# Reading the table places of 32 blocks at once, with x for the residual in 16 pieces

### What does this kernel compute?

```python
sums = jax.ops.segment_sum(edge_attr, src, num_segments=n)          # 100000 x 64 -> 6250 x 64
counts = jax.ops.segment_sum(jnp.ones((edge_attr.shape[0],)), src, num_segments=n)
edge_attr_agg = sums / jnp.maximum(counts, 1.0)[:, None]
combined = jnp.concatenate([x, edge_attr_agg, u_expanded], axis=1)  # 256 + 64 + 128
h = jax.nn.relu(combined @ W1 + b1)                                 # 512
return h @ W2 + b2                                                  # 256
# and outside: layernorm(x + that)
```

### Which lines change?

TensorE goes in turns of 32 blocks and reads 32 registers at the head of each, 8 turns and a rest of 2 blocks; the other engines keep turns of 16. x for the residual is loaded in 16 pieces, one in each of all 16 turns of the DMA queue, in place of 10 pieces in turns 1 to 10; the layers' weights are loaded after the fourth turn and no longer after the first.

```diff
+ADD_BODY = 2 * BODY
-X_PIECES = 10
+X_PIECES = 16
-X_PARTS = 5
+X_PARTS = 4
+ADD_TURNS = SUPER_PAIRS * 2 // ADD_BODY
...
-            super_turn(0)
-            sp.dma_start(w1e_raw, w1[DIM:DIM + FEAT, :]).then_inc(s_w2, 16)
-            sp.dma_start(w2_raw.rearrange("p (k n) -> p k n", n=DIM), w2.rearrange("(k p) n -> p k n", p=P)
-                         ).then_inc(s_w2, 16)
             for k in range(X_PARTS):
-                with sp.Fori(1 + k * X_PART, 1 + (k + 1) * X_PART) as m:
+                with sp.Fori(k * X_PART, (k + 1) * X_PART) as m:
                     super_turn(m)
                     for lo, hi in ((0, XPART), (XPART, NP)):
-                        sp.dma_start(xs[lo:hi, bass.ds(m * X_PIECE - X_PIECE, X_PIECE)],
-                                     x_v[lo:hi, bass.ds(m * X_PIECE - X_PIECE, X_PIECE)]).then_inc(s_xs[k], 16)
-            with sp.Fori(X_PIECES + 1, SUP_TURNS) as m:
-                super_turn(m)
+                        sp.dma_start(xs[lo:hi, bass.ds(m * X_PIECE, X_PIECE)],
+                                     x_v[lo:hi, bass.ds(m * X_PIECE, X_PIECE)]).then_inc(s_xs[k], 16)
+                if k == 0:
+                    sp.dma_start(w1e_raw, w1[DIM:DIM + FEAT, :]).then_inc(s_w2, 16)
+                    sp.dma_start(w2_raw.rearrange("p (k n) -> p k n", n=DIM), w2.rearrange("(k p) n -> p k n", p=P)
+                                 ).then_inc(s_w2, 16)
             super_turn(SUP_TURNS, SUPER_PAIRS - SUP_TURNS * PAIR_BUFS)
...
-            table_regs = [pe.alloc_register(f"table_reg{k}") for k in range(BODY)]
+            table_regs = [pe.alloc_register(f"table_reg{k}") for k in range(ADD_BODY)]
...
-            def super_turn(m, count=BODY):
-                pe.load(table_regs[0:count], where_row[0:1, bass.ds(m * BODY, count)])
+            def super_turn(m, count=ADD_BODY):
+                pe.load(table_regs[0:count], where_row[0:1, bass.ds(m * ADD_BODY, count)])
...
-                    pe.wait_ge(s_hot_d, m * BODY + (k + 1))
+                    pe.wait_ge(s_hot_d, m * ADD_BODY + (k + 1))
                     if k % 2 == 0:
-                        pe.wait_ge(s_hot_a, m * PAIR_BUFS + (k // 2 + 1))
+                        pe.wait_ge(s_hot_a, m * (ADD_BODY // 2) + (k // 2 + 1))
...
-                                                        sup[k][:, r, part * PLANE:part * PLANE + ROW],
+                                                        sup[k % BODY][:, r, part * PLANE:part * PLANE + ROW],
...
-            with pe.Fori(0, SUP_TURNS) as m:
+            with pe.Fori(0, ADD_TURNS) as m:
                 super_turn(m)
-            super_turn(SUP_TURNS, 2 * SUPER_PAIRS - SUP_TURNS * BODY)
+            super_turn(ADD_TURNS, 2 * SUPER_PAIRS - ADD_TURNS * ADD_BODY)
```

More of the change, by code:

```diff
@@ L91 @@
 LOOK = (BATCHES - SOON) // 2
-X_PIECES = 10
+X_PIECES = 16
 X_PIECE = COLS * DIM // X_PIECES
-X_PARTS = 5
+X_PARTS = 4
 X_PART = X_PIECES // X_PARTS
 B2_AHEAD = 3
-assert X_PIECES < SUP_TURNS
+ADD_TURNS = SUPER_PAIRS * 2 // ADD_BODY
+assert X_PIECES == SUP_TURNS and X_PIECE * X_PIECES == COLS * DIM
 STEPS = COLS // 2
```

### What did one profiled run look like?

The page is one execution under the profiler, slowest core; times in us unless marked ns, Lnnn a source line. Parts: engine busy times, 40 slices in busy tenths (PEclk is TensorE's granted clock), DMA queues, the critical chain, the costliest instruction groups (busy, mean ns, idle before and its releaser), DMA issues.

```text
span 882.0 us, 32606 instructions
## 1 busy us (share of the span) xinstructions
PE 790.4 (90%) x11466; PEld 732.3 (83%) x11467; DVE 710.0 (80%) x2328; ACT 492.7 (56%) x998; POOL 440.5 (50%) x429
## 2 busy tenths in 40 slices
PE   5678999999999999999999768898988887999996
PEld 3467888988898988988999668898988887999995
DVE  8499977988888888888888088888889887577785
ACT  1134556656665566655665545555555553678775
POOL 3055567877777777777777220000001000587883
PEclk9879999999999999999999999999999999799999
DMA  8244587677766776667764289899997781011111
GB/s 194 65 157 135 171 178 218 203 211 217 229 206 204 216 230 215 212 195 218 229 183 170 78 287 272 281 284 276 280 275 236 223 244 32 13 60 48 59 55 63
DMA packets 170992, 161.40 MB, mean 183 GB/s; under 512 B 111654, under 2 KB 151705, under 8 KB 170830
## 3 DMA queue, kind: packets, MB, share of 16 engines
q1 hardware_dynamic: 152398, 102.18, 42.1%
q0 software_dynamic: 18560, 58.82, 19.4%
HBM read 95.32 MB, written 65.63 MB: 182 GB/s over the span
## 4 chain that ended last, share of the span: by engine, by line
PE 60%; DVE 10%; DMA 10%; POOL 9%; issue 6%; ACT 3%; SPq 1%; DVEq 0%; ACTq 0%; POOLq 0%
PE ps L840 21%; PE ps L785 16%; PE ps L892 8%; POOL sorted_rows L530 6%; PE ps L717 6%; DMA sorted_rows<-payload,idx 6%; PE ps L876 5%; DVE onehot L1135 3%; POOL sorted_rows L536 2%; DVE perm L1045 2%; ACT payload L586 2%; DMA where_d<-where 1%; PE ps L734 1%; DVE pre L1030 1%; DVE picked L1033 1%
## 5 line engine op out<-in xcount | busy, mean ns | idle before, releaser
L530 POOL DMA_INDIRECT sorted_rows<-payload,idx x264 | 296.7, 1124 | 146.5 <-issue 55.2
L785 PE MATMUL ps<-attr_buf,perm 128*128 128x198 bf16 x3168 | 311.7, 256 | 20.7 <-DVE perm L1045 12.2
L785 PEld LDWEIGHTS ps<-attr_buf,perm 128*128 128x128 bf16 x3168 | 290.1, 97 | 38.9 <-issue 21.1
L586 ACT CAST payload<-ps 128x792 bf16<-128x792 f32 x264 | 213.7, 828 | 190.6 <-PE ps L785 163.3
L1045 DVE TENSOR_SCALAR perm<-place_of,pos 128x470 bf16<-128x470 int16 x792 | 239.4, 362 | 18.6 <-PE ps L785 16.8
L1135 DVE TENSOR_SCALAR onehot<-node_of,sup 128x256 bf16<-128x256 int16 x903 | 197.0, 290 | 58.7 <-PE ps L840 27.1
L840 PE MATMUL ps<-sup,onehot 128*128 128x65 bf16 x6192 | 200.7, 194 | 34.6 <-DVE onehot L1135 27.3
L840 PEld LDWEIGHTS ps<-sup,onehot 128*128 128x128 bf16 x6192 | 198.2, 98 | 37.3 <-issue 37.3
L642 ACT ACTIVATE apart<-node_of,sup 128x256 bf16<-128x256 int16 x129 | 65.5, 508 | 110.3 <-PE ps L840 106.1
L565 POOL TENSOR_TENSOR h_low<-pre,h_high 128x500 fp32r<-128x500 f32 x50 | 62.2, 1263 | 113.8 <-ACT pre L666 113.8
L717 PE MATMUL ps<-xt,w1x 128*128 128x125 f32 x800 | 100.3, 279 | 4.7 <-ACT xt L591 4.7
(11 more groups left out here) (144 smaller groups left out, 691.7 us busy)
## 6 DMA issues: line engine op xcount, KB each, us to landing
sup<-sorted_rows SPq DMA_DIRECT2D x129, 396.0 KB, 4.1
attr_buf<-in_edge_attr SPq DMA_DIRECT2D x43, 576.0 KB
xs<-in_x SPq DMA_DIRECT2D x10, 560.0 KB
out<-z SPq DMA_DIRECT2D x25, 224.0 KB
x_stage<-in_x SPq DMA_DIRECT2D x47, 112.0 KB
sorted_rows<-payload,idx POOLq DMA_INDIRECT x264
pre<-jump_d SPq DMA_DIRECT2D x1, 1560.0 KB, 10.5
pre<-first_d SPq DMA_DIRECT2D x1, 780.0 KB, 7.3
```

The source lines that it names most:

```text
L530: pool.indirect_dma_start(out=sorted_rows, out_offset=bass.IndirectOffsetOnAxis(ap=idx[:, n:n + 1], axis=0), in_=payload[s][:, :], in_offs ...
L586: nc.scalar.copy(payload[s][:, :].rearrange("p (r w) -> p r w", w=PART), slots_p[s % PSUM_BUFS]).then_inc(s_pay, 1)
L785: last = nc.tensor.matmul(slot_p[s % PSUM_BUFS][r].rearrange("p (h f) -> p h f", f=PLANE), places, parts[:, :, s * BT + t, :, 1], start=(t ...
```

### How long did it take before?

| | |
|---|---|
| median time of 3 runs | 879.44 us (877.54 to 882.0) |
| the profiled execution | 883.84 us, its span 882.0 us |
| TensorE busy | 790.4 us (90% of the span) |
| VectorE busy | 710.0 us (80%) |
| chain that ended last, by engine | PE 60%, DVE 10%, DMA 10%, POOL 9%, issue 6% |
| matmuls of the adding stage | from 509.5 to 741.3 us |
| one of its turns, start to start | 13.87 us (558.46 to 572.34) |

### What happened to the run time?

The kernel now needs 4.9% more time.

The changed kernel took 922.79 us (median of 10 runs, 916.0 to 929.85), the kernel before 879.59 us (10 runs, 875.53 to 882.41). The ratio is 1.0487, with a 95% interval of 1.0457 to 1.0518: about 43 us slower.

A forecast was written before the change was run, and what follows sets the result against it. The prediction took TensorE to bound the adding stage, with VectorE close behind. From 879.4 us it took 7.5 us for fewer reads and added 3.4 us for first code fetches: 875.3 us, range 868 to 884 us.

The forecast's parts named there:

- 7.5 us won by fewer reads: Adding stage, between TensorE's turns: 8 of 16 gaps removed, 12.6 us, the other 8 lengthened by 5.1 us in all.
- TensorE sets the pace in this stage, VectorE follows: Adding stage: 16 blocks take 12.30 us on TensorE, 12.21 us on VectorE, which waits for TensorE 1.66 to 1.71 us.
- The gap between turns is the read of the registers: Between adding turns: TensorE's 1.57 to 1.62 us standstill was put down to reading the table places.
- A read of 32 takes about 1.74 us, at 40 ns a register: Head of a long turn: slope of 555 ns for 14 registers, lengthening each of 8 remaining gaps by 0.63 us.
- The longer body stays loaded after its first pass: TensorE's adding loop: extra code fetches were charged only in the first pass, since later turns before showed none.
- The first pass costs 3.4 us more: First adding turn: waits of 1.90 and 1.48 us, read as first code fetches; twice the body adds two more.
- The moves of x and the weights cost nothing: Adding stage: moving the weights' casts and additions to x priced together at zero, with no new DMA wait expected.
- The strongest way to slower: Adding loop no longer loaded: four 1.7 us waits in seven later turns, 48 us, about 923 us; any slowdown over 0.5%: 0.16.

### Why was the prediction wrong?

The forecast was 875.3 us, from 7.5 us won by fewer reads and 3.4 us lost to first fetches of code. The kernel took 922.79 us against 879.59. The main cause is that the code of the loop of 32 blocks, about 6.4 packets of 16 KB, does not stay loaded in TensorE. The profile's queue of program code (q8) moved 47 packets in place of 16. In the fourth, sixth and eighth turn the code is fetched again, nine packets each time, with a wait of 8.1 to 9.1 us at the head of the turn and stops of 0.15 to 2.1 us within it, and the clock falls after such waits. With the long turns alone, and the transfers ordered as before, the kernel took 931.14 us; with the new order of transfers alone 883.73 us, beside 880.09 us; with the long turns but code of 5.9 packets, a twelfth of the matmuls left out, there was no refetch, no such wait, and 874.80 us. With the left-out matmuls put back at 35 ns each, 18 us, that would be at most about 893 us, an estimate: about 30 or more of the 43 us are the refetch, with the clock that falls with it. The rest would be lost even with the code loaded, mostly to the clock, which falls after the wait for the longer read too.

In the profiled executions TensorE's adding grew by 44.4 us, idle and busy. They come apart like this, by the idle times ahead of its matmuls (a head is the start of a turn; 3.05 us is the wait at the head of a turn without a fetch):

| part | us |
|---|---|
| refetch: heads 8.13 + 9.06 + 8.59 less 3 x 3.05 | +16.6 |
| refetch: stops within those three turns | +10.25 |
| lower clock: matmuls busy 218.5 against 200.7 | +17.8 |
| fewer but longer reads: heads 3.07 + 2.57 + 3.05 + 3.06 + 3 x 3.05 = 20.9 against 23.9 | -3.0 |
| stops for code within the first turn: 5.83 against 1.90 + 1.48 | +2.45 |
| waits for VectorE beside the casts of the weights: 3.37 in the second turn against 1.80 in the first | +1.6 |
| additions of b2 beside the comparisons, no longer a wait of 1.58 | -1.6 |
| wait ahead of the first matmul | +0.3 |

Point by point:

- TensorE sets the pace in this stage, VectorE follows. Right: VectorE's comparisons took 197.0 us in both kernels, and their idle time grew from 58.7 to 103.2 us, most of it spent waiting for TensorE.
- The gap between turns is the read of the registers. Right: in a kernel with short turns that reads 32 and uses 16 a turn waits 2.67 us in place of 1.57.
- A read of 32 takes about 1.74 us, at 40 ns a register. This term was mis-sized. It took 2.14 us, 64 ns for each register above the 16th, and the undisturbed waits were 3.05 us, nearly twice 1.57. Two short waits became one almost as long as both, and the heads without a fetch won 3.0 us, not 7.5. The three reads do not lie on one line: 40 ns a register from 2 to 16, 64 ns from 16 to 32. Of the wait of 3.05 us, 0.38 us is more than the 2.67 us that the same read costs a short turn; no run shows from what.
- The clock, which the prediction left out: a second step that failed. At waits of 1.57 us the granted clock stayed at 1.00 (2.4 GHz); after waits of 2.67 us it was often 0.50 (1.2 GHz) for some us. A kernel with short code whose turns read 32 registers and use 16 took 911.90 us beside 881.41: 15 heads longer by 1.1 us each make 16.5 us, and the matmuls were busy 15.8 us more (216.5 against 200.7). The fetch brings the clock down as well: with two reads of 16 in the long turn in place of one of 32, the kernel took 920.62 us and the matmuls were still busy for 216.5 us. So the 17.8 us of the table cannot be split between the two causes, and 15.8 us for each must not be added up. In the changed kernel the fifth and seventh turn, without a fetch and after waits of 3.05 and 3.06 us, took 26.84 and 25.85 us of matmuls in place of 24.6. Seven such turns lose 9 to 16 us, an estimate, and the heads win 3.0 us: by this the change makes the kernel slower even with its code loaded. That was not measured with all its matmuls.
- The longer body stays loaded after its first pass. This is the main step that failed: it was fetched again in three of the seven later turns, 26.9 us of waits and stops. It rested on the loop of 3.2 packets, which shows no fetch after its first pass, and was carried over to a loop twice as long with no row to bear it.
- The first pass costs 3.4 us more. Nearly right: its stops for code grew by 2.45 us, from 3.38 to 5.83. The third wait of the first turn before, 1.80 us for VectorE, is not one for code: with the weights loaded later and short turns it was gone, and a wait of 3.32 us for VectorE stood beside the casts.
- The moves of x and the weights cost nothing. Nearly right: about 3 us, ratio 1.0034 (1.0011 to 1.0056), when done alone. With long turns the new order saved 8 us (922.79 against 931.14), and no trace shows by what.
- The strongest way to slower named a loop that no longer stays loaded and 923 us. The direction and even the time are those measured, but the time agrees by chance: it had 48 us of waits in all seven later turns, and the trace has 26.9 us in three of them and 17.8 us of lower clock.

On what a core holds of its code, the Trainium skill, "Runtime: NRT & Kernel Launch", section "Instruction fetch mechanics", gives 128 KiB or 2,048 instructions for TensorE, filled in blocks of 16 KiB (256 instructions) in sequence, and says that a taken branch out of the present two blocks forces a fetch. The blocks of 16 KB are seen here. The two-block rule isn't: loops of 3.2, 5.4 and 5.9 packets go back to their head with no fetch. At 256 instructions to a block, 5.9 and 6.4 packets are estimated at 1,517 and 1,645 instructions, so a loop is fetched again that is below the 2,048. The measurement decides: for this kernel the limit lies between about 5.9 and 6.4 packets. Where in its first packet the loop begins was not varied, and the limit may depend on it.

What stays open: why the fetch comes in every second turn and not in each, why nine packets come for a loop of 6.4, and why of waits of the same 2.67 us some leave the clock alone (with the long turns alone, a wait of 3.08 us ahead of the second turn did so too).

### What carries over to other kernels?

Before a hardware loop is made longer to save something at its head, count its code: the packets on the instruction queue of the profile and the matmuls between the small stops of the first pass give it, and a loop that is fetched once at 3.2 packets says nothing of one at 6.4. A load of registers is priced mostly by the register: two of 16 took 2,214 ns and one of 32 took 2,137, so doubling the size to halve the number saved almost nothing, and a TensorE that stands still for the longer time may restart at half its clock. Two short waits can so be cheaper than one of the same total.

### What did the runs show of the hardware?

- A loop of about 5.9 packets of code of 16 KB on TensorE stayed loaded (19 packets in the whole run); one of about 6.4 was fetched again in every second turn from the third or fourth on (47 packets), in all three kernels that had it.
- A read of registers from SBUF took 553 ns for 2, 1,107 for 16 and 2,137 for 32; in the middle of a turn it stopped the matmuls for 1.19 us, at the head of a loop for 1.57.
- The granted clock fell from 1.00 to 0.50 after waits of only 2.67 us, in 10 of 15 turns, and stayed at 1.00 through waits of 1.57 us between turns of 12.3 us of matmuls.
